# Ternary weights rounded through a 16-bit integer conversion on GpSimd

**Profiler page.** One profiled execution on the slowest core, in us unless ns is written; L12 is line 12 of the kernel. 1 busy time (PEld: TensorE's weight loads), 2 busy tenths in 40 slices (PEclk: granted clock), 3 DMA queues, 4 the chain that ended last, 5 costly groups with the idle time before them and its releaser, 6 DMA issues. The chain is left out here.

```text
span 269.4 us, 4522 instructions; the slowest of 8 cores (266.2 to 269.4 us)
## 1 busy us (share of the span) xinstructions
PE 229.2 (85%) x1560; PEld 177.4 (66%) x1560; DVE 239.4 (89%) x367; ACT 193.2 (72%) x311; POOL 178.3 (66%) x189
## 2 busy tenths in 40 slices
PE   5789379887897749969989798998899998899995
PEld 5538366666797749858869697886754444555574
DVE  3579999999999997999999999999999799879441
ACT  1249149889796649999898896997905899895310
POOL 4214989998669990099998999899466994031100
PEclk9999779999999986999999999999999999999999
DMA  6899300000000002999700000000000000000201
GB/s 166 251 328 281 122 1 1 7 0 0 4 1 0 2 0 96 257 302 309 287 1 2 1 0 2 0 2 1 2 1 0 0 2 1 0 0 0 80 13 67
DMA packets 4672, 17.47 MB, mean 65 GB/s; under 512 B 1237, under 2 KB 1493, under 8 KB 2986
## 3 DMA queue, kind: packets, MB, share of 16 engines
q1 hardware_dynamic: 4650, 17.18, 20.7%
HBM read 16.09 MB, written 1.09 MB: 64 GB/s over the span
## 5 line engine op out<-in xcount | busy, mean ns | idle before, releaser
L519 POOL TENSOR_TENSOR pp<-hh,cb 128x512 f32<-128x512 f32 (+1 forms) x62 | 73.5, 1214 | 21.3 <-DVE hh L1229 20.0
L628 ACT ACTIVATE w<-dsum,neg_a 128x512 f32<-128x512 f32 x64 | 42.2, 713 | 16.8 <-DVE w L1203 13.1
L883 PE MATMUL y<-ident,pp 128*128 128x128 f32 x256 | 42.0, 282 | 10.4 <-POOL pp L519 6.6
L628 ACT ACTIVATE w<-delta,neg_a 128x512 f32<-128x512 f32 x64 | 45.1, 715 | 7.4 <-DVE hh L1229 7.2
L856 PE MATMUL dbu<-dg,dut 128*128 128x128 f32 x256 | 37.1, 297 | 10.6 <-DVE w L1203 8.6
L1229 DVE TENSOR_TENSOR_SCAN hh<-w,hst,aux 128x512 f32<-128x512 f32 (+1 forms) x40 | 42.8, 1100 | 0.8 <-POOL pp L519 0.5
L856 PEld LDWEIGHTS dbu<-dg,dut 128*128 128x128 f32 x256 | 34.0, 209 | 14.2 <-issue 7.6
L883 PEld LDWEIGHTS y<-ident,pp 128*128 128x128 f32 x256 | 27.9, 141 | 20.2 <-POOL pp L519 17.6
L1229 DVE TENSOR_TENSOR_SCAN hh<-w,hst,dbu 128x512 f32<-128x512 f32 (+1 forms) x32 | 36.8, 1190 | 0.2 <-PE dbu L864 0.2
L856 PE MATMUL aux<-dg,dut 128*128 128x128 f32 x256 | 34.0, 282 | 2.1 <-DVE w L1203 1.3
L856 PEld LDWEIGHTS aux<-dg,dut 128*128 128x128 f32 x256 | 31.9, 198 | 3.6 <-issue 3.4
(11 more groups left out here) (176 smaller groups left out, 411.7 us busy)
## 6 DMA issues: line engine op xcount, KB each, us to landing
cb<-in_w_pieces SPq DMA_DIRECT2D x4, 1024.0 KB, 10.3
cb<-c_dram SPq DMA_DIRECT2D x4, 1024.0 KB, 11.6
xl<-in_x_lead SPq DMA_DIRECT2D x4, 256.0 KB, 3.8
xo<-in_x_own SPq DMA_DIRECT2D x2, 512.0 KB, 9.7
hh<-b_dram SPq DMA_DIRECT2D x1, 1024.0 KB, 8.5
work_lead<-in_w_pieces SPq DMA_DIRECT2D x1, 1024.0 KB, 13.5
dsum<-in_w_pieces SPq DMA_DIRECT2D x1, 1024.0 KB, 16.5
xl<-in_w_pieces SPq DMA_DIRECT2D x1, 1024.0 KB, 19.2
```

The source lines that it names most:

```text
L519: nc.gpsimd.tensor_tensor(pp[:, r % 4, lo:hi], hh[:, r % 4, lo:hi], cb[:, n // per, n % per * CH + lo:n % per * CH + hi], ALU.mult).then_i ...
L628: nc.scalar.activation(da[:, g % DA], source, ACT.Exp, scale=neg_a[:, a, n:n + 1]).then_inc(exp_ready, 1)
L883: i = nc.tensor.matmul(y[:, t, a * P:(a + 1) * P], pp[:, r % 4, t * P:(t + 1) * P], ident[:, :], is_transpose=True, start=False, stop=(s = ...
```

**Old kernel.**

| | before |
|---|---|
| median of 3 runs | 271.06 us |
| profiled execution, span | 269.4 us |
| TensorE matmul busy | 229.2 us (85%) |
| VectorE busy | 239.4 us (89%) |
| ScalarE busy | 193.2 us (72%) |
| GpSimd busy | 178.3 us (66%) |
| span of the eight cores | 266.2 to 269.4 us |
| mean granted TensorE clock | 0.975 to 0.987 |

**Computes.**

```python
def ternarize_weights(w):
    gamma = jnp.mean(jnp.abs(w))
    return jnp.sign(jnp.round(w / (gamma + EPS))) * gamma

def bitlinear(x, w):              # values: absmax_quant(layer_norm(x)) @ ternarize_weights(w).T
    xn = layer_norm(x)
    x_hat = xn + stop_gradient(absmax_quant(xn) - xn)
    w_hat = w + stop_gradient(ternarize_weights(w) - w)
    return jnp.einsum('bsd,od->bso', x_hat, w_hat)

x = x + mamba_ssm(_layernorm(x))        # selective scan: h = exp(delta*A)*h + delta*B*u ; y = sum_n h*C ; + x*D
h = bitlinear(_layernorm(x), w_fc)      # 512 -> 2048
x = x + bitlinear(gelu_exact(h), w_proj)  # 2048 -> 512
```

**Patch.** Before, GpSimd scaled a piece by 1/gamma and added 1.5·2^23, which rounds it, in place in float32. Then either ScalarE took the sign of the value less that constant, or VectorE subtracted the constant and cut at 1 (float32 to float16), and then cut at -1 (float16). Now GpSimd scales, cuts at 1 and writes 16-bit integers into the place of the ternary piece, and VectorE cuts at -1 and writes float16 in the same place. The broadcast of C waits for the rounding only. GpSimd's piece 4 waits for the end of the scans.

```diff
-        act_z0=22, ..., round3=61, sign1=56, sign0=62, sign2=62, sign3=62,
+        act_z0=22, ..., round3=61, sign0=60, sign1=61, sign2=62, sign3=63,
...
         def round_weights(pool, k, values):
-            nc.gpsimd.tensor_scalar(values, values, inv_gam[:, k // CG:k // CG + 1], ROUNDER, ALU.mult, ALU.add).then_inc(rounded, 1)
-
-        def signs_on_act(act, k, values):
-            act.wait_ge(rounded, k + 1)
-            nc.scalar.activation(w[:, k], values, ACT.Sign, bias=minus_rounder[:, :]).then_inc(tern_act, 1)
-
-        def signs_on_dve(dve, k, values):
+            nc.gpsimd.tensor_scalar(w[:, k].bitcast(I16), values, inv_gam[:, k // CG:k // CG + 1], 1.0,
+                                    ALU.mult, ALU.min).then_inc(rounded, 1)
+
+        def signs(dve, k):
             dve.wait_ge(rounded, k + 1)
-            nc.vector.tensor_scalar(w[:, k], values, ROUNDER, 1.0, ALU.subtract, ALU.min).then_inc(clipped, 1)
-            dve.wait_ge(clipped, SIGN_BY_DVE.index(k) + 1)
-            nc.vector.tensor_scalar(w[:, k], w[:, k], -1.0, None, ALU.max).then_inc(tern_dve, 1)
+            nc.vector.tensor_scalar(w[:, k], w[:, k].bitcast(I16), -1.0, None, ALU.max).then_inc(tern, 1)
...
                 for g in range(CG):
-                    sp.wait_ge(*tern_of[g])
+                    sp.wait_ge(rounded, g + 1)
...
                 pool.wait_ge(gam_ready, 8)
+                pool.wait_ge(step_done, STEPS + RUNS)
                 round_weights(pool, CG, raw[CG])
...
-                act.wait_ge(step_done, STEPS + RUNS)
-                signs_on_act(act, CG, raw[CG])
                 gelu(1, 3)
...
                     hi_h(0, k)
-                    if k == 1:
-                        signs_on_act(act, CG + 2, raw[CG + 2])
...
                 quantise_x(3)
+                signs(dve, CG)
                 quantise_h(0)
                 low_x(3)
-                signs_on_dve(dve, CG + 1, raw[CG + 1])
+                signs(dve, CG + 1)
                 quantise_h(1)
                 low_h(0, 0)
                 low_h(0, 1)
-                signs_on_dve(dve, CG + 3, raw[CG + 3])
+                signs(dve, CG + 2)
                 low_h(0, 2)
+                signs(dve, CG + 3)
                 low_h(0, 3)
```

More of the change, by code:

```diff
@@ L10 @@
 F16 = mybir.dt.float16
+I16 = mybir.dt.int16
 P = 128
@@ L16 @@
 QB = 128.0
-ROUNDER = 1.5 * 2.0 ** 23
 def build(nc, x_own, x_lead, wx_t, wdt_t, b_dt, a_log, d_param, w_pieces, out):
@@ L93, in build @@
     ABS_BY_DVE = (0, 1, 3)
-    SIGN_BY_DVE = (1, 3, 5, 7)
     ABS_AT = (0, SPLIT // 2, SPLIT - 2, SPLIT)
@@ L106, in build @@
         act_z0=22, act_e0=24, act_z1=28, act_e1=29, act_ln=39, act_dut0=58, act_dut1=60,
-        abs1=0, abs3=7, round0=55, round1=56, round2=58, round3=61, sign1=56, sign0=62, sign2=62, sign3=62,
+        abs1=0, abs3=7, round0=55, round1=56, round2=58, round3=61, sign0=60, sign1=61, sign2=62, sign3=63,
         corr0=31, corr1=35, du0=44, du1=51, ln0=39, ln1=45,
@@ L137, in build @@
         inv_f = sb("inv_f", [P, 1])
-        minus_rounder = sb("minus_rounder", [P, 1])
         w = sb("w", [P, WP, F], F16)
@@ L227, in build @@
         rounded = sem("rounded")
-        clipped = sem("clipped")
-        tern_dve = sem("tern_dve")
-        tern_act = sem("tern_act")
+        tern = sem("tern")
         ud_ready = sem("ud_ready")
@@ L261, in build @@
         ABS_BY_ACT = [k for k in range(CG) if k not in ABS_BY_DVE]
-        SIGN_BY_ACT = [k for k in range(WP) if k not in SIGN_BY_DVE]
-        tern_of = [(tern_dve, SIGN_BY_DVE.index(k) + 1) if k in SIGN_BY_DVE else (tern_act, SIGN_BY_ACT.index(k) + 1)
-                   for k in range(WP)]
         PROD_BY_POOL = [r for r in range(RUNS) if r not in PROD_BY_DVE]
@@ L429, in _ @@
                 nc.gpsimd.memset(inv_f[:, :], 1.0 / F).then_inc(const_ready, 1)
-                nc.gpsimd.memset(minus_rounder[:, :], -ROUNDER).then_inc(const_ready, 1)
                 nc.gpsimd.memset(dsum[:, :, 0:1], 0.0).then_inc(const_ready, 1)
-                pool.wait_ge(const_ready, 6)
+                pool.wait_ge(const_ready, 5)
                 def rstd(k):
@@ L669, in _ @@
                             magnitudes(j)
-                    for j in range(CG):
-                        if j in SIGN_BY_ACT and i == AT[f"sign{j}"]:
-                            signs_on_act(act, j, raw[j])
                     for p in range(PAIRS):
@@ L956, in z @@
                         if k == 0:
-                            for j in range(ND):
-                                pe.wait_ge(*tern_of[j])
+                            pe.wait_ge(tern, ND)
                     if k == 0:
@@ L1001, in project @@
                     if i == 0:
-                        pe.wait_ge(*tern_of[CG + k])
+                        pe.wait_ge(tern, CG + k + 1)
                     if k == 0 and i == 1:
@@ L1145, in _ @@
                 magnitudes(ABS_BY_DVE[0])
-                dve.wait_ge(const_ready, 6)
+                dve.wait_ge(const_ready, 5)
                 dve.wait_ge(id_ready, 2)
@@ L1174, in _ @@
                     for j in range(CG):
-                        if j in SIGN_BY_DVE and i == AT[f"sign{j}"]:
-                            signs_on_dve(dve, j, raw[j])
+                        if i == AT[f"sign{j}"]:
+                            signs(dve, j)
                     for p in range(PAIRS):
```

**Estimate beforehand.** It took TensorE's start behind VectorE's steps to bound the lead, and VectorE's chain, then TensorE after 224 us, the tail. Terms -0.1 - 0.7 + 0.4, about -0.4 us on 271.06, gave 270.6 us, 8 in 10 between 268.8 and 272.6.

**After the run.** Change in run time: +14.2%.

The kernel takes 309.25 us (308.67 to 309.39) where it took 271.06: a ratio of 1.142, interval 1.1396 to 1.1445, so 38 us slower, on all eight cores alike (303.8 to 307.5 us in the profiled execution). The run of 278.42 us before was in the chip's slower state and is left out of the ratio.

What follows compares the result with a forecast made beforehand.

Steps and rivals of the forecast that it cites:

- The step that failed: Lead half's end: the first three GpSimd roundings, on which TensorE's start hangs, keep their order and their 2.1 us.
- The rival: GpSimd's 16-bit writes: 1 us more per rounding, ut scaling 3 us later, tail 2.5 us, 276.5 us; over 2% slower: 0.06.
- The small gain that was forecast: Whole kernel: lead and tail terms together, -0.1 - 0.7 + 0.4, about -0.4 us on 271.06.
- 0.1 us less before the first scan: End of the lead half, about 92 to 113 us: fewer VectorE and ScalarE passes give only 0 to 0.2 us.
- 0.7 us less from a gap of TensorE in the tail: After 224 us: two passes fewer in ScalarE's and VectorE's queues close TensorE's 0.69 us gap at 230.11.
- 0.4 us more: Tail: VectorE's new 0.69 us pass before quantise_h(0) may hold up GpSimd's small operations by some 0.4 us.

**Why the prediction was wrong.**

The measured outcome is 309.25 us where 270.6 was predicted, with 6% for anything over 2% slower. **The main cause is the second operation of GpSimd's rounding pass: min in place of add makes each of the eight 128x2048 passes take 7.16 us or more in place of 1.98. VectorE's one-source passes beside a rounding last until it ends, and TensorE waits for what stands behind the roundings in both queues.** With add put back in place of min (the cut at 1 moved to VectorE, 16-bit integers and everything else kept), the kernel took 270.48 us beside 271.22 of the kernel before. With min alone put into the kernel before, float32 and all other passes kept, it took 314.12 us. So min is both enough for the loss and needed for it.

- *The step that failed: the roundings were taken to keep their 2.1 us.* The prediction carried the time of the old pass over to the new one without a row for it. The diff changed three things in that one instruction, the destination type, the destination buffer and the second operation, and none of the rows that were read showed GpSimd doing the pair mult and min. The passes took 7.16 to 7.57 us. A GpSimd pass whose pair of operations has changed has no measured time until a trace shows one.
- *The rival had the right place and the wrong cause and size.* The strongest way to a slower kernel was given as 1 us more per rounding from the writing of 16-bit integers, for 276.5 us. The type is not the cause: with float16, bfloat16, int32, 8-bit and float32-in-place destinations the pass with min took 7.14 to 7.57 us each, and with int16 and add 1.97 us. The size was 5.2 us per rounding, five times the rival's.
- *How 5.2 us per rounding became 38 us.* Up to the first scan it was 14.2 us. VectorE's four scalings of `ut` took 21.55 us from first to last in place of 6.04 (15.5 more, for three roundings), and TensorE, which needs steps behind them, started 15.25 us later. Of that 1.0 us came back, since the lowered clock lasted less long: TensorE's second group of 16 matmul records took 2.00 us in place of 3.01 (granted clock 0.98 from 119 to 121 us, 0.59 from 103.7 to 106.5 us before). The scans between took about 1 us more, which no run explains. The tail took 22.7 us more. The scalings of two x tiles took 6.64 and 7.34 us in place of 1.47 and 1.01 (11.5 more) and the pair for the first h tile 14.90 in place of 4.80 (10.1 more). After an idle stretch of 11.5 us TensorE's next three groups took 3.60, 0.85 and 2.31 us in place of 1.90, 0.44 and 1.73, 2.7 us more: the granted clock was 0.50 from 260.36 to 263.9 us, which is 1.2 of the full 2.4 GHz. A sign pass of VectorE that now stands ahead of the first h tile added 0.6 us. About 2 us came back, as a wait of VectorE for ScalarE (1.26 us) and an idle gap of TensorE (0.69 us) of the kernel before are gone. The rival had counted 3 us for the scaling of `ut` per microsecond of rounding, as measured (15.5 over 5.2), but only 2.5 us for the tail, where three held groups in a row gave 4.4 (22.7 over 5.2).

```profile
103.75 3.01 PE L856 MATMUL aux<-dg,dut 128*128 128x128 f32 x16
...
118.99 2.00 PE L835 MATMUL aux<-dg,dut 128*128 128x128 f32 x16
```

- *Up to the first scan, GpSimd's own queue alone delays nearly as much.* With the scalings of `ut`, of the x tiles and of the h tiles made two-source operations and the slow roundings kept, the kernel took 296.77 us, 12.5 us less. But TensorE started only 0.7 us earlier (114.75 us in place of 115.45) and the first scan 1.4 us earlier, although the scalings of `ut` now took 5.46 us in place of 21.55. TensorE waited 9.6 us for a diagonal that GpSimd makes behind its third rounding, and a sign pass of VectorE was held for 4.83 us beside the fourth. In the tail the same edit gained 10.9 of the 22.7 us.
- *That the one-source form was what was held* is shown in part. Of the new passes beside a rounding, some ran in their own 0.74 us and some were held: 3.47 and 4.31 us for 512 columns, 5.29 us in place of 1.27 for 1024. VectorE's sign passes, still of one source, were held for up to 6.88 us. In the kernel after itself, VectorE's passes that take one operand from PSUM, the memory that TensorE writes to, ran beside the fourth rounding in 0.68 to 0.69 us each, which is their usual time. How much of the 38 us each hold would cost alone stays open. The Trainium skill, page "SBUF — State Buffer", section "Who interferes with whom", says that a VectorE instruction in a two-port mode and a GpSimd instruction exclude each other for the whole instruction, and that a VectorE instruction with two inputs in SBUF contends with a GpSimd instruction that reads SBUF. The trace agrees on the first: a scaling that began at 224.09 us ended at 230.73, and the rounding beside it ran from 223.30 to 230.46. On the second it agrees only partly, since three of the four two-input scalings of `ut` were not slowed at all.
- *The small gain that was forecast was there, and was hidden.* The prediction had 0.1 us less before the first scan, 0.7 us less from a gap of TensorE in the tail, and 0.4 us more because a new sign pass of VectorE holds up GpSimd's small operations there. With add in place of min the first scan started at 112.25 us (112.65 before), of which 0.27 us was there already when the first rounding started. The sign pass took 0.69 us on integers as predicted. From the end of the scans to TensorE's first group behind the first h tile it took 0.3 us more. The gap of 0.69 us was gone: TensorE's groups follow each other there with no idle time. The kernel was 0.2% faster (ratio 0.9982, 0.9965 to 0.9999), about 0.5 us, where 0.4 was forecast.

The rows that show the cause best are two of GpSimd's lines in one kernel whose eight roundings each had another form, mult with min from float32 to float32 in place and mult with add from float32 to int16 (busy us and mean ns behind the bar):

```profile
L292 POOL TENSOR_SCALAR dsum<-dsum,inv_gam 128x2048 f32<-128x2048 f32 x1 | 7.2, 7156 | 0.0
...
L281 POOL TENSOR_SCALAR w<-cb,inv_gam 128x2048 int16<-128x2048 f32 x1 | 2.0, 1973 | 0.5 <-DVE inv_gam L1127 0.5
```

**What to carry to other kernels.**

When a diff changes the operation of an engine's pass, not only its type or place, the old duration is no evidence for the new one: find a row with the same pair of operations, or give the unknown a wide range and a real chance. On GpSimd a tensor_scalar made of mult and add was 3.6 times as fast as one of mult with min, max or subtract; put the cuts into VectorE's pass, where a second one was free here (0.69 us with one or two). And price a longer GpSimd instruction by what stands behind it in its own queue and by what VectorE does beside it. Here 5.2 us more on each of eight cost 38 us: in the lead the diagonal that TensorE needs came behind three roundings, as VectorE's scalings of `ut` did, and in the tail the scalings of two x tiles and of the first h tile each lasted until one or two roundings ended. Taking away one of two such delays gained little where the other ended at nearly the same time.

**What the runs showed that I had not expected.**

- GpSimd's tensor_scalar on 128x2048 float32: 1.90 to 2.12 us for mult and add, add and mult, mult and mult (up to 2.40 us for the same pair in the kernel itself); 7.14 to 7.57 us for mult with min, max or subtract; 5.39 us for min alone and 5.61 us for mult alone. So a second operation that does nothing, add 0, makes mult 2.8 times as fast. The Trainium skill, page "GPSIMD Engine Reference", section "Performance versus the Vector engine", has 1.03 cycles per element for bodies of at most two operations; an estimate from it, with the page's 1.2 GHz, is 1.76 us for 2048 elements. The fast pairs lie near that, at 1.90 to 2.12 us; those with min, max or subtract do not follow it, and the measurement decides.
- The type of GpSimd's destination made no difference: int16, int32, uint8, bfloat16, float16 and float32 all took 7.14 to 7.57 us with min, and int16 took the time of float32 with add (1.97 and 1.98 us).
- VectorE's pass from int16 to float16 took 0.69 us on 128x2048, as from float16 to float16, and a second operation in it added nothing (median 688 ns with two, 686 with one).
- VectorE's two-source passes were not free of GpSimd either: 3.47 and 4.31 us beside a rounding, where others of the same kind took 0.74 to 0.75.
